# Masks of both fills first, then the score products of the two fills in turn

## The chip, the cores and the metric

The kernel runs on all 8 cores of one Trainium2 chip. Each core computes 4 of the 32 batches, with the same program. The metric is the device time in microseconds of the slowest core. The profile is that of core 6.

## The reference, cut to what matters

Four residual stages follow each other on x (32 batches, 256 rows, 256 columns): a Fourier attention, a quantised feed forward net, a causal attention of 16 heads with 16 columns each, and a mixture of 8 experts with a shared one. The change touches the third only:

```python
scores = jnp.einsum('bhqd,bhkd->bhqk', q, k) * scale
causal_mask = jnp.tril(jnp.ones((S, S), dtype=bool))
scores = jnp.where(causal_mask, scores, jnp.finfo(scores.dtype).min)
attn = jax.nn.softmax(scores, axis=-1)
out = jnp.einsum('bhqk,bhkd->bhqd', attn, v)
```

q comes from the layer norm of the second stage's output; k and v are the context itself.

## The kernel before, in words

A batch goes through stage a (Fourier attention, first part), f (its end, and the feed forward net), b (causal attention, gates) and e (9 experts, an `up` and a `down` product each). Every engine runs the same list of steps, `ORDER` (parsed into `SCHEDULE`), written out by hand, in which steps of several batches are mixed; each engine does its own part of each step, in that order, and semaphores join them. So an engine that waits in one step holds back all steps behind it. b0 to b3 below are the attention stages of the four batches.

All PSUM results are "fills" of 8 banks. `place_fills` gives the banks out round and round in the order of the list, so a fill waits (`wait_free`, on TensorE) until the fill 8 places before it has been drained by ScalarE or VectorE.

In the attention a head's query and key are padded to 64 partitions, so that the product of one head uses 64 of TensorE's 128 rows: fills of an even number have their operands in partitions 0 to 63, odd ones in 64 to 127. Scores are computed twice. The steps `max0` to `max5` make 12 fills `row_max`, two a step: a product of the identity with the mask writes the mask into the bank (start=True), the score products add to it, and VectorE takes the maximum of each row (`tensor_reduce`, L1424). Then `shift` transposes the queries again, now with the maximum in a spare column (L717 on TensorE; it waits for the last of the 12 reductions), and `exp0` to `exp5` make 12 fills `exp` without a mask, which ScalarE exponentiates (L923) and GpSimd masks (L1174). Fills 0 to 7 are wide, two heads with 256 columns each; fills 8 to 11 are narrow, four heads with 128 columns each.

Between `max` and `shift` the list puts other work that does not need the maxima: in b1 `down4` of an expert, in b2 `down1` and `nyquist` (12 tiny transposes, L770, whose result goes through ScalarE into a chain of small products on GpSimd, L1097 to L1109), in b3 `down3`. In b0 `nyquist` stands in the middle of the `max` steps. On VectorE the list has, in b1, the end of the step `ham3` and `spectrum` (L1282 to L1290) after the reductions; they feed the inverse transform on TensorE (L783, L785), which stands right after `shift`. In b2 they come later, beside the `exp` steps, with the same inverse transform behind them.

Of the kernel before, what the change touches and what calls it, by code (L numbers as in the profile page):

```python
# [14 lines left out]
P = 128  # L15
# [309 lines left out]
def attention_round(n):  # L325

    r, g = n // 4, n % 4
    return (g, [2 * r, 2 * r + 1], 256) if r < 2 else (g, [0, 1, 2, 3], 128)


def build(nc, x, ctx_in, gains, wq_t, wkv_t, bias_qkv, w1_t, b1, w2_t, b2, gate_t, lb,
# [6 lines left out]
    with ExitStack() as stack:  # L338
        def sb(name, shape, dt=F32):
            return stack.enter_context(nc.sbuf_tensor(name, shape, dt))  # L340

        def sem(name):
            return stack.enter_context(nc.semaphore(name))
# [7 lines left out]
        mask_sb = sb("mask_sb", [P, P], BF16)  # L351
        ident_sb = sb("ident_sb", [P, P])
        ident16_sb = sb("ident16_sb", [P, P], BF16)
# [88 lines left out]
        def psum(name):  # L442
# [7 lines left out]
        Bb = Fills("b", FILLS_B, banks, sem("s_b_full"),  # L450
                  {"act": sem("s_b_drained_act"), "dve": sem("s_b_drained_dve")})
# [165 lines left out]
        def _(pe):  # L617
            mm = nc.tensor.matmul

            def wait_free(stage, it, key):  # L620

                fill = BEFORE[stage, it, key]
                if fill is None:
                    return
                stage, it, key = fill
                if stage in FILLS_OF:
                    {"a": A, "f": Fr, "b": Bb}[stage].wait_drained(pe, it, key)
                elif stage == "p":
                    pe.wait_ge(s_prep_steps, 2)
                else:  # L630
                    pe.wait_ge(s_relu if key[0] == "up" else s_acc, it * ROUND + key[1] + 1)
# [14 lines left out]
            def scores(it, kind, n0):  # L646

                _, chunks, w = attention_round(n0)
                wide = len(chunks) == 2

                def start_masked(n):

                    ps = Bb.bank(it, (kind, n))[:, :]
                    if wide:
                        ps = ps.rearrange("p (h c) -> p h c", h=2)[:, :, 128:256]
                    else:
                        ps = ps.rearrange("p (h c) -> p h c", h=4)
                    mm(ps, ident16_sb[:], mask_sb[:].unsqueeze(1).broadcast_to([P, 2 if wide else 4, P]),  # L658
                       start=True, stop=False, skip_group_check=True)

                head, whole, late = slice(0, 128), slice(0, 256), slice(128, 256)
                if kind == "row_max":
                    rows, cols = (late, whole) if wide else (head, head)
                else:
                    rows, cols = (head, whole) if wide else (late, late)
                for n in (n0, n0 + 1):
                    g = n % 4
                    half = slice(64 * (g % 2), 64 * (g % 2) + 64)
                    wait_free("b", it, (kind, n))
                    if kind == "row_max":  # L670
                        start_masked(n)
                    for i, c in enumerate(chunks):
                        two = 2 * c + g // 2
                        queries, keys = q_t[half, two, :], k_t[half, it % BUFS, two, :]
                        left, right = (queries, keys) if kind == "row_max" else (keys, queries)
                        last = mm(Bb.bank(it, (kind, n))[:, i * w:(i + 1) * w], left[:, rows], right[:, cols],  # L676
                                  start=kind == "exp", stop=True, skip_group_check=True)
                    last.then_inc(Bb.s_full, 1)

            def mix(it):  # L680

# [145 lines left out]
            def stage_b(it, name):  # L827
# [5 lines left out]
                elif name.startswith("max"):  # L833
                    k = int(name[3])
                    A.wait_drained(pe, it, ("keys_T", 1))
                    Bb.wait_drained(pe, it, ("query_T", min(k // 2, 1)))
                    scores(it, "row_max", 2 * k)
                elif name == "shift":
                    Bb.wait_drained(pe, it, ("row_max", 11))
                    for n in range(2):  # L840
                        pad_transposes(it, Bb, "shifted_T", n, q_pad)
                elif name.startswith("exp"):
                    k = int(name[3])
                    Bb.wait_drained(pe, it, ("shifted_T", min(k // 2, 1)))
                    scores(it, "exp", 2 * k)
                elif name == "mix":
                    mix(it)
                elif name == "heads":
                    heads(it)
                elif name == "moe":  # L850
                    pe.wait_ge(s_y, it + 1)
                    wait_free("b", it, ("moe_T", 0))
                    for m in range(2):
                        for t in range(TILES):
                            last = nc.tensor.transpose(Bb.bank(it, ("moe_T", 0))[:, m * S + t * 128:m * S + (t + 1) * 128],
                                                       q_sb[:, t, m * 128:(m + 1) * 128], ident_sb[:])
                    last.then_inc(Bb.s_full, 1)
                elif name == "logits":
                    pe.wait_ge(s_const_late, 16 * N_LATE)
                    Bb.wait_drained(pe, it, ("moe_T", 0))  # L860
                    wait_free("b", it, ("logits", 0))
                    for t in range(TILES):
                        for m in range(2):
                            last = mm(Bb.bank(it, ("logits", 0))[:, t * E:(t + 1) * E],
                                      y_t[:, m, it % BUFS, t * 128:(t + 1) * 128], gate_sb[:, m, :],
                                      start=m == 0, stop=m == 1)
                    last.then_inc(Bb.s_full, 1)
# [725 lines left out]
```

## Time and profile before

| what | value |
|---|---|
| median of 2 runs | 369.45 us (369.17 to 369.73) |
| the profiled execution's own time | 366.42 us |
| its span, first to last instruction of the slowest core | 364.4 us |
| spans of the 8 cores | 359.4 to 364.4 us |
| mean granted TensorE clock of the cores | 0.920 to 0.932 |
| busy in the span | PE 83%, DVE 62%, PEld 59%, ACT 47%, POOL 38% |

PE is TensorE's matmuls, PEld its weight loads, DVE VectorE, ACT ScalarE, POOL GpSimd. A matmul record is longer than the time that the next one waits for it, since matmuls overlap in the array: what one costs is read from the starts of neighbours. The granted clock is 1.00 at 2.4 GHz and 0.50 at 1.2 GHz. The span is 2.0 us shorter than the execution's time; the medians of the runs are 3.0 us above that execution.

### The profile page before, as it was taken

What the parts mean: (1) busy time and instruction counts of PE and PEld (TensorE: products, weight loads), DVE (VectorE), ACT (ScalarE), POOL (GpSimd) and SP (SyncE); (2) the same over time, 40 slices, a digit from 0 to 9 for tenths busy, and PEclk for the clock granted to TensorE, in tenths of its full rate; (3) what the DMA queues carried; (4) which work ended last, traced back from release to release, by engine and by line L of the source; (5) the groups of instructions that cost most, each with busy time, mean ns of one, the idle gap of its engine ahead of it and who ended that gap; (6) DMA issues with size and microseconds to landing.
All of it is one profiled execution on the core that took longest, in us unless ns stands there. A gap on an engine that the chain in (4) does not pass through costs nothing.

```text
span 364.4 us, 5382 instructions; the slowest of 8 cores (359.4 to 364.4 us)
## 1 busy us (share of the span) xinstructions
PE 304.1 (83%) x1868; PEld 216.2 (59%) x1872; DVE 227.7 (62%) x569; ACT 170.6 (47%) x254; POOL 138.3 (38%) x400
## 2 busy tenths in 40 slices
PE   1864667497896987999979779969998999989996
PEld 0532343263444565856857456647786857778884
DVE  2249365738956869897566959984396594164322
ACT  2274074413275662442886434262476445823341
POOL 6704767311267780151741860274223100520000
PEclk9998586968589998999998899996999999999999
DMA  7999100000000000000000000000000000000000
GB/s 175 294 342 326 59 29 0 0 0 3 0 2 2 2 0 2 0 1 2 0 2 0 31 0 1 3 0 2 0 2 0 31 0 0 2 2 29 2 0 29
DMA packets 5963, 12.51 MB, mean 34 GB/s; under 512 B 1265, under 2 KB 4785, under 8 KB 5426
## 3 DMA queue, kind: packets, MB, share of 16 engines
q1 hardware_dynamic: 5938, 12.18, 10.6%
q8 instruction: 15, 0.25, 0.3%
q14 instruction: 10, 0.08, 0.1%
HBM read 11.13 MB, written 1.05 MB: 33 GB/s over the span
## 4 chain that ended last, share of the span: by engine, by line
PE 51%; DVE 18%; POOL 13%; issue 7%; ACT 6%; DMA 3%; SPq 1%; POOLq 0%; DVEq 0%; ACTq 0%
PE ps L882 14%; PE ps L891 13%; DVE q_pad L1424 4%; PE ps L676 4%; DMA probs<-in_w_t 3%; PE ps L783 3%; PE ps L823 2%; PE ps L694 2%; PE ps L717 2%; PE ps L785 2%; POOL st L1082 2%; PE ps L658 2%; SPq L581 1%; POOL st L514 1%; PE ps L807 1%
## 5 line engine op out<-in xcount | busy, mean ns | idle before, releaser
L891 PE MATMUL ps<-moe_sb,relu_sb 128*128 128x256 f32 x288 | 70.1, 388 | 0.0
L882 PE MATMUL ps<-y_t,moe_sb 128*128 128x256 f32 x288 | 68.5, 383 | 0.0
L891 PEld LDWEIGHTS ps<-moe_sb,relu_sb 128*128 128x128 f32 x288 | 54.6, 194 | 8.4 <-issue 0.6
L882 PEld LDWEIGHTS ps<-y_t,moe_sb 128*128 128x128 f32 x288 | 53.9, 191 | 8.3 <-issue 1.2
L1501 DVE SCALAR_TENSOR_TENSOR xacc<-ps,gate,xacc 128x256 f32<-128x256 f32 x64 | 27.9, 477 | 33.1 <-PE ps L891 32.9
L1032 ACT ACTIVATE relu_sb<-ps 128x512 f32<-128x512 f32 x36 | 21.6, 599 | 51.5 <-PE ps L882 51.3
L1174 POOL TENSOR_SCALAR_AFFINE_SELECT probs<-probs 128x256 f32<-128x256 f32 (+1 forms) x48 | 23.0, 505 | 36.8 <-ACT probs L923 35.9
L1424 DVE TENSOR_REDUCE q_pad<-ps 128x2 f16<-128x512 f32 (+1 forms) x48 | 29.1, 684 | 0.1
L923 ACT ACTIVATE probs<-ps 128x512 f32<-128x512 f32 x48 | 24.4, 613 | 9.2 <-PE ps L676 9.2
L923 ACT ACTIVATE q_t<-ps 128x1024 f16<-128x1024 f16 x16 | 15.5, 1018 | 22.3 <-PE ps L717 22.3
L639 PE MATMUL ps<-ident_sb 128*128 128x512 bf16 x62 | 18.5, 425 | 8.1 <-DVE identh_sb L1233 8.1
L1034 ACT ACTIVATE relu_sb<-relu_sb 128x512 f32<-128x512 f32 x36 | 22.7, 630 | 1.2
L676 PE MATMUL ps<-k_t,q_t 64*128 64x256 f16 (+1 forms) x128 | 20.0, 261 | 0.0
L1097 POOL TENSOR_TENSOR nyq_prod<-nyq 64x16 f32<-64x16 f32 x8 | 2.8, 349 | 45.1 <-ACT nyq L971 44.8
L783 PE MATMUL ps<-prod_sb,idft_sb 128*128 128x256 f32 x32 | 11.8, 503 | 9.6 <-POOL nyq_out L1109 6.9
L658 PE MATMUL ps<-mask_sb,ident_sb 128*128 128x256 bf16 (+1 forms) x48 | 16.3, 339 | 0.6 <-DVE q_pad L1424 0.4
L923 ACT ACTIVATE int_t<-ps 128x1024 bf16<-128x1024 bf16 (+1 forms) x12 | 10.6, 882 | 12.9 <-PE ps L816 8.9
L1368 DVE SCALAR_TENSOR_TENSOR hid<-ps,st,b_sb 128x512 f32<-128x512 f32 x16 | 11.3, 745 | 7.2 <-PE ps L807 7.2
L923 ACT ACTIVATE k_t<-ps 128x1024 f16<-128x1024 f16 x8 | 7.8, 1021 | 17.1 <-PE ps L717 17.1
L761 PE MATMUL ps<-wkv_sb,dc_t 128*128 128x512 f32 x32 | 15.0, 614 | 0.3 <-ACT dc_t L923 0.3
L639 PEld LDWEIGHTS ps<-ident_sb 128*128 128x128 bf16 x62 | 6.1, 108 | 14.6 <-DVE identh_sb L1233 8.1
L1082 POOL TENSOR_TENSOR st<-st,powers 128x2 f32<-128x2 f32 x20 | 14.3, 714 | 1.0
(185 smaller groups left out, 560.0 us busy)
## 6 DMA issues: line engine op xcount, KB each, us to landing
moe_sb<-in_moe_t SPq DMA_DIRECT2D x2, 2304.0 KB, 18.4
probs<-in_w_t SPq DMA_DIRECT2D x2, 1024.0 KB, 10.1
x_all<-in_x SPq DMA_DIRECT2D x4, 256.0 KB, 10.7
ctx_all<-in_ctx_in SPq DMA_DIRECT2D x4, 256.0 KB, 6.6
out_x<-xacc SPq DMA_DIRECT2D x4, 256.0 KB, 2.1
wkv_sb<-in_wkv_t SPq DMA_DIRECT2D x1, 512.0 KB
b_sb<-in_b SPq DMA_DIRECT2D x1, 512.0 KB, 10.9
dft_sb<-in_dft SPq DMA_DIRECT2D x1, 256.0 KB, 4.9
```

What stands on the lines that cost most here:

```text
L639: mm(banks[BANKS - 1][:, :], ident16_sb[:], ident16_sb[:].unsqueeze(1).broadcast_to([P, 4, P]), start=True, stop=True)
L658: mm(ps, ident16_sb[:], mask_sb[:].unsqueeze(1).broadcast_to([P, 2 if wide else 4, P]), start=True, stop=False, skip_group_check=True)
L676: last = mm(Bb.bank(it, (kind, n))[:, i * w:(i + 1) * w], left[:, rows], right[:, cols], start=kind == "exp", stop=True, skip_group_check= ...
L783: mm(o, idft_sb[:, part, c * 128:(c + 1) * 128], spec_out[:, part].rearrange("p c n -> p (c n)"), start=part == 0, stop=False)
L882: last = mm(up_ps[:, m * S:(m + 1) * S], moe1_sb[:, c, at + m * 128:at + (m + 1) * 128], y_t[:, c, u % BUFS, :], start=c == 0, stop=c == 1)
L891: last = mm(down_ps[:, t * 256:(t + 1) * 256], relu_sb[:, g % HIDDEN_BUFFERS, m, t * 128:(t + 1) * 128], moe2_sb[:, m, at:at + 256], start ...
L923: nc.scalar.activation(out_ap, in_ap, func, scale=scale).then_inc(ring.s_drained["act"], 1)
L1032: nc.scalar.activation(hidden, banks[BANK["e", u, ("up", k)]][:, :], ACT.Relu).then_inc(s_relu, 1)
L1034: nc.scalar.activation(hidden, hidden, ACT.Square).then_inc(s_sq, 1)
L1174: g.affine_select(out=diagonal, in_=diagonal, compare_op=ALU.is_ge, fill=0.0, base=0, pattern=[[0, len(chunks)], [1, 128]], channel_multip ...
L1424: drained(Bb, v.tensor_reduce(o, Bb.bank(it, ("row_max", n))[:, :].rearrange("p (h k) -> p h k", k=w), AX.X, ALU.max, negate=True))
L1501: last = v.scalar_tensor_tensor(sums, down_ps[:, n * 256:(n + 1) * 256], w, sums, ALU.mult, ALU.add)
```

## The change

`scores` makes one step (two fills). Before, each fill was written whole: wait for its bank, mask (row_max only), its products. Now both banks are waited for, with each mask right behind its wait; then the products alternate between the two fills, product i of the even fill, product i of the odd one; the two signals `s_full` sit on each fill's last product as before. The number and shapes of the instructions stay the same.

```diff
-                def start_masked(n):
-
-                    ps = Bb.bank(it, (kind, n))[:, :]
-                    ...
-                    mm(ps, ident16_sb[:], mask_sb[:].unsqueeze(1).broadcast_to([P, 2 if wide else 4, P]),
-                       start=True, stop=False, skip_group_check=True)
-
                 ...
                 for n in (n0, n0 + 1):
-                    g = n % 4
-                    half = slice(64 * (g % 2), 64 * (g % 2) + 64)
                     wait_free("b", it, (kind, n))
                     if kind == "row_max":
-                        start_masked(n)
-                    for i, c in enumerate(chunks):
+                        ps = Bb.bank(it, (kind, n))[:, :]
+                        if wide:
+                            ps = ps.rearrange("p (h c) -> p h c", h=2)[:, :, 128:256]
+                        else:
+                            ps = ps.rearrange("p (h c) -> p h c", h=4)
+                        mm(ps, ident16_sb[:], mask_sb[:].unsqueeze(1).broadcast_to([P, 2 if wide else 4, P]),
+                           start=True, stop=False, skip_group_check=True)
+                last = {}
+                for i, c in enumerate(chunks):
+                    for n in (n0, n0 + 1):
+                        g = n % 4
+                        half = slice(64 * (g % 2), 64 * (g % 2) + 64)
                         two = 2 * c + g // 2
                         queries, keys = q_t[half, two, :], k_t[half, it % BUFS, two, :]
                         left, right = (queries, keys) if kind == "row_max" else (keys, queries)
-                        last = mm(Bb.bank(it, (kind, n))[:, i * w:(i + 1) * w], left[:, rows], right[:, cols],
-                                  start=kind == "exp", stop=True, skip_group_check=True)
-                    last.then_inc(Bb.s_full, 1)
+                        last[n] = mm(Bb.bank(it, (kind, n))[:, i * w:(i + 1) * w], left[:, rows], right[:, cols],
+                                     start=kind == "exp", stop=True, skip_group_check=True)
+                for n in (n0, n0 + 1):
+                    last[n].then_inc(Bb.s_full, 1)
```

## Rows read from the trace of the kernel before

**Rows 1.** Stretches (max stages): us, busy PE PEld DVE ACT POOL, granted clock, DMA.
```profile
85.40:96.60 11.20, 9.87 (x56) 3.97 (x56) 11.06 (x25) 1.09 (x3) 3.86 (x19) 0.67 0.00 1
157.26:165.95 8.69, 8.69 (x53) 4.26 (x51) 8.62 (x17) 1.37 (x3) 3.77 (x15) 1.00 0.00 1
222.78:231.47 8.69, 8.69 (x53) 4.26 (x51) 8.35 (x23) 1.96 (x4) 0.00 (x0) 1.00 0.00 1
293.66:302.35 8.69, 8.69 (x53) 4.26 (x51) 8.45 (x20) 1.90 (x3) 0.00 (x0) 1.00 0.00 0
```

**Rows 2.** Timeline of PE in b3: start, duration, operation, tiles, form, count.
```profile
293.66 0.27 PE L658 MATMUL ps<-mask_sb,ident_sb 128*128 128x256 bf16 x1
293.87 0.39 PE L676 MATMUL ps<-k_t,q_t 64*128 64x256 f16 x2
294.19 0.28 PE L658 MATMUL ps<-mask_sb,ident_sb 128*128 128x256 bf16 x1
...
301.71 0.39 PE L658 MATMUL ps<-mask_sb,ident_sb 128*128 128x512 bf16 x1
302.03 0.39 PE L676 MATMUL ps<-k_t,q_t 64*128 64x128 f16 x4
302.35 1.99 PE L891 MATMUL ps<-moe_sb,relu_sb 128*128 128x256 f32 x8
304.18 1.06 PE L717 MATMUL ps<-identh_sb,q_pad 128*128 128x128 f16 x16
```

**Rows 3.** Timeline of DVE in b3.
```profile
296.53 7.26 DVE L1424 TENSOR_REDUCE q_pad<-ps 128x2 f16<-128x512 f32 x12
```

**Rows 4.** Timeline of PE in b1: exp2, exp3 and exp4, and what follows.
```profile
174.50 0.85 PE L676 MATMUL ps<-q_t,k_t 64*128 64x256 f16 x16
175.28 1.99 PE L891 MATMUL ps<-moe_sb,relu_sb 128*128 128x256 f32 x8
```

**Rows 5.** Timeline of DVE in b1.
```profile
159.84 7.26 DVE L1424 TENSOR_REDUCE q_pad<-ps 128x2 f16<-128x512 f32 x12
...
168.41 0.28 DVE L1290 TENSOR_TENSOR prod_sb<-mat_q 128x128 f32<-128x128 f32 x1
```

**Rows 6.** Timeline of PE in b1: shift and the inverse transform.
```profile
167.78 1.06 PE L717 MATMUL ps<-identh_sb,q_pad 128*128 128x128 f16 x16
168.79 1.10 PE L783 MATMUL ps<-prod_sb,idft_sb 128*128 128x256 f32 x4
```

**Rows 7.** Timeline in b2; in brackets the idle time before, and its releaser.
```profile
233.40 0.55 PE L770 MATMUL ps<-ident_sb,nyq_row 1*64 1x1 f32 x12
...
234.05 0.90 PEld L717 LDWEIGHTS ps<-identh_sb,q_pad 128*128 128x128 f16 x16 [0.19 <-DVE q_pad L1424]
...
234.24 0.21 POOL L1097 TENSOR_TENSOR nyq_prod<-nyq 64x16 f32<-64x16 f32 x1 [17.19 <-ACT nyq L971]
```

**Rows 8.** Timeline in b0: the first transposes of shift.
```profile
96.66 1.14 PE L717 MATMUL ps<-identh_sb,q_pad 128*128 128x128 f16 x9 [0.93 <-DVE q_pad L1424]
```

**Rows 9.** Timeline in b2, beside the exp steps.
```profile
240.15 2.50 DVE L1283 TENSOR_TENSOR mat_q<-prod_sb 128x128 f32<-128x128 f32 x1
...
240.66 2.25 POOL L1174 TENSOR_SCALAR_AFFINE_SELECT probs<-probs 128x256 f32<-128x256 f32 x6
...
244.44 0.89 PE L783 MATMUL ps<-prod_sb,idft_sb 128*128 128x256 f32 x3 [2.79 <-issue]
```

**Rows 10.** Timeline of DVE in b0, the same operation.
```profile
101.91 0.50 DVE L1283 TENSOR_TENSOR mat_q<-prod_sb 128x128 f32<-128x128 f32 x1
```

**Rows 11.** Busy time by stretch, columns as in Rows 1.
```profile
205.20:208.60 3.40, 3.22 (x19) 2.35 (x17) 3.33 (x11) 1.62 (x2) 3.06 (x9) 0.50 0.02 5
213.86:216.58 2.72, 0.00 (x1) 0.03 (x1) 0.74 (x2) 1.23 (x2) 2.12 (x10) 1.00 0.00 0
216.58:222.70 6.12, 6.12 (x40) 5.40 (x41) 4.24 (x13) 3.48 (x4) 0.47 (x1) 1.00 0.01 1
246.10:252.90 6.80, 6.80 (x30) 4.86 (x30) 3.19 (x8) 2.06 (x4) 2.29 (x5) 0.50 0.01 2
```

More of the change, by code:

```diff
@@ L649, in scores @@
                 wide = len(chunks) == 2
-                def start_masked(n):
-                    ps = Bb.bank(it, (kind, n))[:, :]
[L654 to L657, printed above, removed]
-                    mm(ps, ident16_sb[:], mask_sb[:].unsqueeze(1).broadcast_to([P, 2 if wide else 4, P]),
-                       start=True, stop=False, skip_group_check=True)
                 head, whole, late = slice(0, 128), slice(0, 256), slice(128, 256)
```

## The prediction

> **What bounds the kernel now.** I read the spans and clocks of the cores first, then the busy time of the stretches in which the change has work, then the timelines of PE and DVE in them. By the page PE is the busiest engine, with 83% of the span, so time taken off PE looks like time taken off the kernel. The four max stages say otherwise. In b1, b2 and b3 PE is busy for all of the 8.69 us, but DVE for 8.35 to 8.62 of them too; in b0 PE has gaps and DVE has none to speak of [rows 1]. In b3 the 12 reductions run back to back for 7.26 us, to 303.79 [rows 3], which is 0.605 us a fill, and PE starts the shift, the first step that needs them, at 304.18 [rows 2]. DVE is thus 0.39 us ahead of PE there. In b2 the shift's weight loads wait for the last reduction already [rows 7], in b0 for 0.93 us [rows 8]. In b1 the reductions end at 167.10 and the shift starts at 167.78, but the next PE step is the inverse transform at 168.79 [rows 6], whose last input DVE finishes at 168.69 [rows 5]. So in all four stages VectorE is the bound, or nearly, behind a busy PE, and its reductions start when VectorE's own earlier work ends.
>
> **The step gets shorter on PE.** Now a wide fill takes 0.53 us: 0.21 from mask to products, 0.32 for two products and the change back to a mask [rows 2]. A narrow fill takes 0.64 (0.32 and 0.32). What two masks in a row cost no row shows. At best the second streams at once behind the first; the mask's 0.21 holds the streaming of 256 columns and a change from 128 rows to 64. Two 256 column products take 0.32 with their change back, so I put 0.11 on each half of that change and 0.11 on the streaming: second mask 0.11 wide, 0.21 narrow; at worst 0.21 and 0.32. What the alternating products cost is shown by the exp fills, which have no masks between them: 8 products with 256 columns and 8 with 128 took 0.78 us from the first start to the next step's start [rows 4]. One after another, at 0.11 and 0.055, they would need 1.32 us. So two fills on different row halves already run side by side, even issued fill by fill. The second fill's products then cost nothing. New wide step: 0.11 + 0.21 + 0.32 = 0.64 against 1.06, 0.42 less; narrow 0.21 + 0.32 + 0.32 = 0.85 against 1.28, 0.43 less. At worst (masks do not overlap, products do) 0.32 each. For 24 steps that is 10 us of PE time at best, 7.7 at worst, of which 2.5 us (at worst 1.9) fall before each shift.
>
> **The exp steps: nothing.** [Rows 4] shows them side by side before the change. The Trainium skill ("TensorE: Matmul & The Clock Gate", Part 3, on packing small matmuls) says that matmuls start and end strictly in program order and that those on distinct row groups run together. By that rule only neighbours could pair, a wide exp step would drop from three slots of 0.11 to two and a narrow one from seven of 0.055 to four, and the 24 steps would give back 3.1 us of PE time; the row speaks against that, since 0.78 us leaves no slot unpaired. The one new wait, for both banks before the first product, holds a fill back by at most one drain, and what is queued behind it on PE needs both fills issued anyway: zero.
>
> **What the shorter max steps are worth.** b3: PE reaches the shift at 301.7 instead of 304.18, waits for 303.79, and starts it some 0.05 us later: 0.35 us gained, 2.1 us of idle made. Everything behind it hangs on that shift, so the 0.35 reaches the end. b1: the shift moves up by 0.6 us, but the inverse transform still waits for 168.69: gain 0.1 at most, taken as 0; idle 1.9 us before the shift and 0.7 behind it. b0: the shift waited already, gain 0. The full signal of a step's first fill comes about 0.1 us later; DVE is behind PE in each stage, so nobody waits for it. b2: the shift itself gains 0. But the nyquist transposes stand before it, and they need only PE: they move up by what PE has saved minus its waits for banks, which now go at DVE's pace (each of the last three steps needs a fill 8 places back drained, 0.605 us a fill); I get 1.3 us. GpSimd's chain starts 0.8 us behind the transposes' start [rows 7], so it too starts 1.3 us earlier. That matters. In b2 the chain is late, the masks of exp pile up behind it and then run six in a row for 2.25 us, and the DVE operation beside them takes 2.50 us [rows 9]; in b0, where the masks come one by one, the same operation takes 0.50 [rows 10]. The inverse transform, 2.79 us of PE idle, waits for that DVE chain [rows 9]. With GpSimd 1.3 us or more earlier the pile mostly goes: up to 2.0 us gained, on the path. Bounds 0 (if other VectorE operations are held instead) and 2.0; I take 1.9, as one mask at a time is the pattern of b0. The Trainium skill ("SBUF — State Buffer", on the two sides of the memory) says that VectorE with two SBUF inputs and GpSimd lock one port pair for an instruction, the other being blocked; rows 9 agree, the 2.50 ending with the run of masks.
>
> **The clock.** The idle that I make is not free. After the 2.79 us of idle in b2 the granted clock is 0.50 for the stretch 246.10 to 252.90; elsewhere another stretch of 3.40 us has 0.50; yet after 2.72 us of idle at 213.86 it stayed at 1.00 [rows 11]. A fall of 3.4 us costs 1.7 us where PE is the bound, the one after the inverse transform 3.4. I expect new falls behind the idle of 2.1 us in b3 and of 2.6 in b1, at even odds each, where PE is the path again: 0 to 3.4 us together; taken as one fall, 1.7.
>
> **Sum.** -0.35 - 1.9 + 1.7 = -0.55 us. On the profiled execution that is 365.9. The median of the runs lies 3.0 us above that execution, and falls of the clock that differ by core and run are my guess for the difference; I apply the sum to the median: 369.45 - 0.55 = 368.9. By its own bounds this case lies between 367.3 and 370.5.
>
> **Rivals.**
> - *The pile goes and the clock stays up.* No new falls, and with less idle before the inverse transform half of the 6.80 us stretch at 0.50 goes too: -0.35 - 1.9 - 1.7 gives 365.5. For it: the direct path from nyquist to GpSimd. Against: the same change makes PE idle in b1 and b3.
> - *Slower: idle turns into half clock.* PE in the max stage then works for 0.64 of each 1.21 us that DVE needs for two fills. If the clock falls in b1 and b3, and in b2 early enough that down1 runs at half speed and nyquist comes no earlier, the sum is -0.35 + 3.4: 372.5. It decides at the shift of b1 (167.1 to 172): if the inverse transform there runs at 0.50, this has begun. For it [rows 11] and that the slowest of 8 cores counts, each with falls of its own. Against: 2.72 us without a fall.
> - *The full gain.* If VectorE were not the bound, all 10 us: 359.5. Against it every row of DVE above.
> - *The change does not shorten the step*: the array changes rows at each product, or masks and products still follow one by one. Then nothing moves: 369.4.
>
> **How the numbers follow.** Forecast 0.42, pile gone 0.25, half clock 0.23, full gain 0.04, no shorter 0.06. The range, 365.0 to 373.0, takes in the forecast, the last case and the times of the two middle rivals with 0.5 us to spare for their own bounds (how long a fall lasts); it leaves out the full gain and some 0.1 beyond these ends. About 2% is what a measurement of this kernel can tell from no change, that is below 362.1 or above 376.8: faster 0.05 (the full gain, and a little of the pile), slower 0.02, the rest within.
>
> **What would show it.** Right: in the max steps of the changed kernel two masks, then the products, a wide step of 0.64 us; the 12 reductions still 7.26 us and starting where they did; the shift of b2 and b3 waiting for q_pad L1424, in b3 some 2 us; the transposes L770 of b2 about 1.3 us further ahead of the shift and the DVE operation of 2.50 us shorter. Wrong: reductions with gaps between them, or starting earlier (then DVE was not the bound); a step of 1.0 us (no overlap); L1283 or its neighbours still at 2 us or more; a granted clock of 0.50 right behind the shifts of both b1 and b3 (the slower rival) or of 1.00 at both and after the inverse of b2 (the faster one).

## The result, and the profile after

The changed kernel takes 366.12 us in the median, against 368.0 for the kernel before on the same chip. The ratio is 0.9946, with a 95% interval of 0.9928 to 0.9964: about 2.0 us less, which is real and well under 2%. Repeated on another chip it gave 0.9967 (0.9938 to 0.9996). All ratios, intervals and counts of cores here leave out runs and cores of which one half of the chip had been slowed (a lower granted clock), which is why medians of some runs below lie far above 370.

The profiled execution took 364.37 us (before 366.42), with a span of 362.4 (364.4). The shares of busy time are almost those of before (PE 82% against 83%, DVE 63% against 62%).

The change can only be read stretch by stretch. Lines stand 2 lower than before: masks L663, score products L673, `shift` L715, inverse transform L781, reductions L1422.

**The shorter step, and what it leaves.** The timeline of PE in b2 of the changed kernel, core 0 (start, duration, operation, tiles, form, count; in brackets idle before and its releaser); these lines answer to [rows 2] and [rows 7]:

```profile
221.52 0.38 PE L663 MATMUL ps<-mask_sb,ident_sb 128*128 128x256 bf16 x2
221.83 0.39 PE L673 MATMUL ps<-k_t,q_t 64*128 64x256 f16 x4
222.16 0.39 PE L663 MATMUL ps<-mask_sb,ident_sb 128*128 128x256 bf16 x2
...
226.22 0.28 PE L663 MATMUL ps<-mask_sb,ident_sb 128*128 128x256 bf16 x1 [0.67 <-DVE q_pad L1422]
...
228.11 0.59 PE L663 MATMUL ps<-mask_sb,ident_sb 128*128 128x512 bf16 x2
228.63 0.40 PE L673 MATMUL ps<-k_t,q_t 64*128 64x128 f16 x8
228.96 1.99 PE L889 MATMUL ps<-moe_sb,relu_sb 128*128 128x256 f32 x8
230.88 0.55 PE L768 MATMUL ps<-ident_sb,nyq_row 1*64 1x1 f32 x12
...
232.80 1.07 PE L715 MATMUL ps<-identh_sb,q_pad 128*128 128x128 f16 x16 [1.37 <-DVE q_pad L1422]
...
241.73 1.10 PE L781 MATMUL ps<-prod_sb,idft_sb 128*128 128x256 f32 x4 [1.34 <-issue]
```

A wide step takes 0.64 us from start to start (0.31 for two masks, 0.33 for four products), where two fills took 1.06. A narrow one takes 0.85 (0.52 and 0.33). PE soon has to wait for a bank that a reduction must drain (0.67), and again for the last reduction before `shift` (1.37). The transposes of `nyquist` start 1.92 us ahead of `shift`, against 0.65 in [rows 7].

The timeline of DVE on the same core, b2, and that of POOL:

```profile
225.47 7.27 DVE L1422 TENSOR_REDUCE q_pad<-ps 128x2 f16<-128x512 f32 x12
234.39 3.20 DVE L544 TENSOR_TENSOR prod_sb<-mat_q,key_value 128x256 f32<-128x256 f32 x8
...
237.63 0.89 DVE L1276 TENSOR_TENSOR prod_sb<-prod_sb 128x512 f32<-128x512 f32 x1
...
239.79 0.48 DVE L1281 TENSOR_TENSOR mat_q<-prod_sb 128x128 f32<-128x128 f32 x1
```

```profile
231.72 0.20 POOL L1095 TENSOR_TENSOR nyq_prod<-nyq 64x16 f32<-64x16 f32 x1 [15.94 <-ACT nyq L969]
...
235.96 0.68 POOL L1107 TENSOR_TENSOR nyq_out<-nyq,ident_sb 64x256 f32<-64x256 f32 x1
237.56 3.39 POOL L1172 TENSOR_SCALAR_AFFINE_SELECT probs<-probs 128x256 f32<-128x256 f32 x6 [0.92 <-ACT probs L921]
```

The 12 reductions still take 7.27 us. Counted from b2's `max0`, GpSimd's chain starts at 10.20 us (231.72 - 221.52), before at 11.46 (234.24 in [rows 7], 222.78 in [rows 1]), so 1.26 us earlier. Before, GpSimd reached the exp masks when four of the six exponentials were done, and ran the six masks back to back in 2.25 us [rows 9]. Now it waits for the first exponential (the 0.92 us), and the six masks take 3.39 us, 0.42 to 0.85 each, in turns with VectorE's operations; the DVE operation of 2.50 us takes 0.48. But its neighbours grew. Of the kernel before, the timeline of DVE on core 6:

```profile
235.65 2.79 DVE L544 TENSOR_TENSOR prod_sb<-mat_q,key_value 128x256 f32<-128x256 f32 x8
238.47 0.70 DVE L1278 TENSOR_TENSOR prod_sb<-prod_sb 128x512 f32<-128x512 f32 x1
```

The eight multiplications now take 3.20 us, since one of them takes 0.83 beside GpSimd's `nyq_out` (L1107), and two later operations went from 0.70 and 0.68 to 0.89 each beside the first masks.

**By stretches.** Each mark is the start of a step's first matmul, read from PE's timelines; the end is that of PE's last matmul. Core 0 shows the usual case, core 6 the other one. Times in us.

| stretch | core 0 before | after | core 6 before | after |
|---|---|---|---|---|
| b0 `max0` to b1 `max0` | 71.9 | 71.5 | 71.8 | 69.9 |
| b1 `max0` to inverse | 11.5 | 11.5 | 11.5 | 12.8 |
| inverse to b2 `max0` | 53.9 | 53.9 | 54.0 | 57.6 |
| b2 `max0` to inverse | 21.6 | 20.2 | 21.7 | 19.5 |
| inverse to b3 `max0` | 49.2 | 46.2 | 49.2 | 46.2 |
| b3 `max0` to `shift` | 10.5 | 10.2 | 10.5 | 10.2 |
| `shift` to end | 56.7 | 56.7 | 56.7 | 56.8 |

A "fall" of the clock is here a stretch with a granted clock of 0.50. Cores come in two patterns of where the clock falls in b0 and b1; the kernel before had both, so core 6's first two rows (-1.9 and +1.3) are such a swap and not the change. Where a fall ends 3 to 5 us ahead of b2's `max0`, b2 is shorter: 21.0 us before (cores 1, 2 and 4), 19.5 now (cores 5 and 6). So b2 gives 1.4 to 1.5 us in either pattern.

In b0 `shift` comes 11.2 us behind `max0` in both kernels. In b1 it moves up by 0.6 us, but the inverse stays at 11.5. In b3 it waits for the last reduction and comes 0.33 us earlier; the timeline of PE of the changed kernel, core 0:

```profile
298.08 1.07 PE L715 MATMUL ps<-identh_sb,q_pad 128*128 128x128 f16 x16 [2.06 <-DVE q_pad L1422]
```

The rest is the clock. A part of it, the 0.4 us of core 0's first row, lies in b0 behind `shift`: the fall there lasts from 91.6 to 101.8 instead of 88.6 to 102.2. The busy time by stretch of core 0 behind b2's inverse, first of the kernel before, then of the changed one (stretch, length, busy PE PEld DVE ACT POOL, granted clock, DMA):

```profile
245.60:249.00 3.40, 3.40 (x22) 2.10 (x21) 0.67 (x1) 0.25 (x1) 0.00 (x0) 0.50 0.03 5
279.70:283.10 3.40, 3.40 (x19) 2.53 (x19) 1.14 (x4) 2.06 (x3) 0.00 (x0) 0.50 0.22 77
```

```profile
245.60:249.00 3.40, 3.40 (x16) 3.02 (x17) 3.15 (x10) 1.87 (x4) 2.63 (x6) 1.00 0.00 0
```

Before, five of eight cores fell to 1.2 GHz behind b2's inverse, for 3.4 us and again at 279, or once for 6.8 us as in [rows 11]; this costs them 3.0 us (49.2 against 46.2). After the change none does. Against this, two of eight cores, 5 and 6, now fall behind b1's `shift`. The stretch of core 5:

```profile
168.60:175.30 6.70, 6.69 (x19) 3.88 (x20) 1.91 (x7) 0.97 (x2) 1.80 (x4) 0.50 0.00 0
```

Core 0 has 1.00 in the same place (167.6 to 174.4). The fall makes the way to b2's `max0` 3.7 us longer (57.6 against 53.9), of which 0.7 comes back in b2 (19.5 against 20.2). These two cores set the time (spans of the cores of the changed kernel):

```profile
core 0: 358.4 us, clock 0.937
...
core 5: 362.4 us, clock 0.925
core 6: 362.2 us, clock 0.929
```

Core by core the spans went from 0.1 us longer (core 4) to 5.2 shorter (core 0). The kernel gained 2, because its time is that of the slowest.

### The profile page after: what moved, and what is told of

It reads as the page before. It is cut to its first block and busy times, and to the rows that moved or that the text cites. A ratio compares the mean times of both kernels' runs of the same rounds, so it can differ in the third digit from the quotient of the medians.

```text
span 362.4 us, 5386 instructions; the slowest of 8 cores (358.4 to 362.4 us)
## 1 busy us (share of the span) xinstructions
PE 296.1 (82%) x1872; PEld 212.5 (59%) x1872; DVE 227.0 (63%) x569; ACT 170.2 (47%) x254; POOL 137.5 (38%) x400
## 3 DMA queue, kind: packets, MB, share of 16 engines
HBM read 11.13 MB, written 1.05 MB: 34 GB/s over the span
## 5 line engine op out<-in xcount | busy, mean ns | idle before, releaser
L1172 POOL TENSOR_SCALAR_AFFINE_SELECT probs<-probs 128x256 f32<-128x256 f32 (+1 forms) x48 | 23.8, 521 | 35.5 <-ACT probs L921 34.3
L1422 DVE TENSOR_REDUCE q_pad<-ps 128x2 f16<-128x512 f32 (+1 forms) x48 | 29.2, 685 | 0.7 <-PE ps L673 0.7
L781 PE MATMUL ps<-prod_sb,idft_sb 128*128 128x256 f32 x32 | 12.7, 535 | 8.8 <-POOL nyq_out L1107 6.7
L715 PE MATMUL ps<-identh_sb,q_pad 128*128 128x128 f16 x128 | 10.1, 242 | 10.3 <-DVE q_pad L1422 7.4
L715 PEld LDWEIGHTS ps<-identh_sb,q_pad 128*128 128x128 f16 x128 | 8.8, 110 | 12.2 <-DVE q_pad L1422 8.5
L663 PE MATMUL ps<-mask_sb,ident_sb 128*128 128x256 bf16 (+1 forms) x48 | 12.5, 322 | 3.6 <-DVE q_pad L1422 2.7
```

Of the source, the lines that this page charges most:

```text
L715: last = nc.tensor.transpose(tp[:, c, t * 128:(t + 1) * 128], pad[:, at:at + 2, :].rearrange("p h j -> p (h j)"), identh_sb[:])
L781: mm(o, idft_sb[:, part, c * 128:(c + 1) * 128], spec_out[:, part].rearrange("p c n -> p (c n)"), start=part == 0, stop=False)
L1172: g.affine_select(out=diagonal, in_=diagonal, compare_op=ALU.is_ge, fill=0.0, base=0, pattern=[[0, len(chunks)], [1, 128]], channel_multip ...
L1422: drained(Bb, v.tensor_reduce(o, Bb.bank(it, ("row_max", n))[:, :].rearrange("p (h k) -> p h k", k=w), AX.X, ALU.max, negate=True))
```

## The experiments

The theory to test: PE's step is shorter because the masks stand together; the exp steps give nothing; VectorE bounds the max stages; b2 gains because GpSimd's masks no longer meet VectorE's chain; and new idle costs clock in b1. Each rival denies one of these.

**1. Masks together, products fill by fill** (loops swapped):

```diff
-for i, c in enumerate(chunks):
-    for n in (n0, n0 + 1):
+for n in (n0, n0 + 1):
+    for i, c in enumerate(chunks):
         last[n] = mm(...)
```

> Half of the change alone: both masks first, then the products fill by fill, not in turn. Theory S (fills on different row halves run side by side whatever their order in the program; the whole gain is that the two masks stand together): a wide max step takes the same 0.64 us as in the changed kernel and a narrow one 0.85, and the time is the changed kernel's, ratio to before about 0.995. Rival T (only neighbours in the program pair, so the turn matters): a wide step takes 0.75 us, a narrow one 1.0, the exp steps as before; the ratio still lies near 0.995 to 1.000, since VectorE is the bound, so here the length of the step in the trace decides.

The timeline of PE in b2, core 2:

```profile
221.90 0.38 PE L663 MATMUL ps<-mask_sb,ident_sb 128*128 128x256 bf16 x2
222.22 0.40 PE L673 MATMUL ps<-k_t,q_t 64*128 64x256 f16 x4
222.54 0.39 PE L663 MATMUL ps<-mask_sb,ident_sb 128*128 128x256 bf16 x2
```

Again 0.64 us a wide step, and b2 from `max0` to the inverse 20.2 us. So grouping the masks makes the whole difference and the alternation of products none. The median was 377.42 us against 374.62. There is no ratio: two runs count, 366.8 and 366.5 us, beside six of the kernel before with 368.0 to 369.5, so this verdict is mainly the trace's. Five of its eight cores fell behind b1's `shift`.

**2. The new form in the exp steps only:**

```diff
+def scores(it, kind, n0):
+    (scores_joint if kind == "exp" else scores_whole)(it, kind, n0)
```

> The products in turn in the exp steps only; the max steps are written fill by fill as before. Theory S: nothing changes, ratio 1.000 within its interval, and exp2 to exp4 of b1 take 0.78 us from their first start to the next step's, as before. Rival T: each wide exp step is 0.11 us shorter and each narrow one 0.16, up to 3.1 us in all on TensorE, ratio down to 0.992.

The timeline of PE in b1, core 3, exp2 to exp4:

```profile
173.49 0.83 PE L707 MATMUL ps<-q_t,k_t 64*128 64x256 f16 x16
174.26 1.99 PE L926 MATMUL ps<-moe_sb,relu_sb 128*128 128x256 f32 x8
```

0.77 us against 0.78 in [rows 4], and every stretch of the max and exp steps stays as before (b2 21.6 on core 3). The median was 373.15 us, the ratio 0.9957 (0.9914 to 0.9999). Its interval just leaves out 1, but no such stretch of the trace is shorter. In its profile two of six cores fell behind b2's inverse, where the kernel before had five of eight; whether such luck makes the 0.4% one profile does not show.

**3 and 4. Only b2, and all but b2** (`if it == 2` and `if it != 2` for the choice above):

> The change in the third batch's attention (b2) alone. My theory: nearly all of the gain arises there, because its nyquist transposes move up and GpSimd's chain with them; the stretch from the first mask of b2 to the inverse transform behind it shrinks from 21.6 us to about 20.2, and the granted clock no longer falls behind that transform. Ratio about 0.994, or a little better than the whole change, because b1 makes no idle time. Rival (the gain is spread over the stages by the shorter steps): a third or a quarter of it, ratio about 0.998.

> The change in b0, b1 and b3, and not in b2. My theory: about 0.3 us gained at the shift of b3, and on some cores a fall of the clock behind the shift of b1 that costs up to 3.4 us; ratio 0.999 to 1.004. Rival (gain spread over the stages): three quarters of the gain, ratio about 0.996.

Only b2: 364.87 us, ratio 0.9887 (0.9853 to 0.9922), the lowest median of this study, some 4 us under the kernel before. In its trace b2 takes 20.2 us in the common pattern (core 4: 222.5 to 242.7) and 19.5 in the other (cores 2, 3 and 5), and no core falls in b1; on cores 2 and 3 a fall at 278 us remains and costs 1.6. All but b2: 377.58 us, ratio 1.0124 (1.0058 to 1.019), some 4.6 us slower by two runs, and worse than expected. It has the costs without the gain: b2 takes 21.6 us in the common pattern, 6 of 8 cores fall behind b2's inverse, 5 behind b1's `shift`, and 5 behind b3's. The last shows on core 1, the timeline of PE and the stretch:

```profile
300.02 1.55 PE L752 MATMUL ps<-identh_sb,q_pad 128*128 128x128 f16 x16 [2.04 <-DVE q_pad L1459]
301.37 3.18 PE L917 MATMUL ps<-y_t,moe_sb 128*128 128x256 f32 x8
```

```profile
300.40:303.80 3.40, 3.40 (x19) 2.95 (x17) 0.34 (x1) 1.94 (x2) 0.00 (x0) 0.51 0.00 0
```

The eight products that take 1.99 us at full clock take 3.18, and `shift` to the mix 13.8 us instead of 12.2. The two ratios multiply to 1.001, while the whole change has 0.9946: the parts do not add. Behind b3's `shift` five cores fall here, with an idle time of 2.04 us, and none in two profiles of the changed kernel, with 2.06. What decides it no run here shows.

**5. `nyquist` earlier, without the change** (the list of the kernel before):

```diff
-e1 down1
 a3 nyquist
+e1 down1
```

> The kernel before, its steps written fill by fill, with one line of the order moved: the third batch's nyquist transposes stand ahead of down1 instead of behind it, 1.9 us earlier on TensorE. Theory N (the gain comes from GpSimd's chain starting earlier and no longer piling up on the exp masks): nearly the whole gain of the change without the change; from the first mask of b2 to the inverse transform 21.6 becomes about 20.2 us, the clock does not fall behind the transform; ratio 0.989 to 0.994, as with the change in b2 alone. Rival M (the gain comes from the shorter max steps themselves): ratio 1.000.

372.57 us in the median, ratio 0.9839 (0.9705 to 0.9974). Core 5, the timelines of DVE and POOL in b2:

```profile
240.20 0.48 DVE L1283 TENSOR_TENSOR mat_q<-prod_sb 128x128 f32<-128x128 f32 x1
...
231.46 0.21 POOL L1097 TENSOR_TENSOR nyq_prod<-nyq 64x16 f32<-64x16 f32 x1 [15.27 <-ACT nyq L971]
...
237.96 3.40 POOL L1174 TENSOR_SCALAR_AFFINE_SELECT probs<-probs 128x256 f32<-128x256 f32 x6 [2.15 <-ACT probs L923]
```

With no score step touched, moving 12 tiny transposes ahead of one `down` product gives 0.48 us instead of 2.50, b2 20.2 us (221.9 to 242.1) and 46.2 from the inverse to b3's `max0`, without a fall; so on all eight cores. The ratio rests on two runs of each kernel. b2's gain needs no shorter step: in the changed kernel it is the earlier `nyquist`, and the shorter steps are only the means.

That the fall behind the inverse vanishes goes with it. In the kernel before and in runs 2 and 4 PE idles 2.3 to 2.8 us ahead of b2's inverse, and 13 of 22 cores fall behind it; in the changed kernel (twice) and in runs 1, 3, 5 and 11 it idles 1.35 us, and none of 36 does.

**6. `nyquist` later, with the change** (`a3 nyquist` behind `b2 shift`):

> The changed kernel with those transposes put behind the shift of b2. Theory N: GpSimd's chain starts about 0.9 us later than in the kernel before, so a pile of exp masks forms again and a VectorE operation beside it takes 2 us or more; the stretch from the first mask of b2 to the inverse transform goes back to 21.6 us or more, and the ratio to 1.005 to 1.02, as with the change everywhere but in b2. Rival M: ratio as the changed kernel, 0.995.

376.43 us; the ratio, 0.9831 (0.9607 to 1.0056), decides nothing. The expectation of a stall missed: b2 took 20.5 us on core 7. Its timelines, DVE, POOL and PE:

```profile
239.31 0.28 DVE L1281 TENSOR_TENSOR mat_q<-prod_sb 128x128 f32<-128x128 f32 x1
...
240.37 0.29 DVE L1288 TENSOR_TENSOR prod_sb<-mat_q 128x128 f32<-128x128 f32 x1
...
241.61 0.61 POOL L1107 TENSOR_TENSOR nyq_out<-nyq,ident_sb 64x256 f32<-64x256 f32 x1
242.18 1.48 POOL L1172 TENSOR_SCALAR_AFFINE_SELECT probs<-probs 128x256 f32<-128x256 f32 x4
...
242.51 1.10 PE L781 MATMUL ps<-prod_sb,idft_sb 128*128 128x256 f32 x4 [1.05 <-POOL nyq_out L1107]
```

The chain starts 2.5 us later than in the kernel before, not 0.9, and the masks pile up only at 242.18, when VectorE's part had ended at 240.66. So "earlier is better" was too simple. What costs is a pile of masks that meets VectorE's chain. Behind it the pile is cheap, and then the inverse waits 1.05 us for GpSimd instead.

**7. Shorter reductions, before and after:** the row maximum is taken over the first half of the columns of each score fill only; the rest of the computation is the same.

```diff
-... .rearrange("p (h k) -> p h k", k=w), AX.X,
+... .rearrange("p (h k) -> p h k", k=w)[:, :, 0:w // 2], AX.X,
```

> The kernel before with each row maximum taken over the first half of its columns only (so its result is not the reference's): the 48 reductions take about 0.42 us instead of 0.68, 0.34 instead of 0.605 from one to the next. Theory D (VectorE bounds the max stages): TensorE, at 1.06 us a step, is now the bound there; each stage gains at most the lead it had, 0.4 us in b3 and 0 to 0.6 in the others (b2 and b0 more, where the shift waited), ratio 0.990 to 1.000.

> The changed kernel with the same halved reductions. Theory D: with VectorE out of the way the shorter steps reach the path: the shift of b3 comes 1.5 to 2.4 us earlier after its first mask than in the kernel before with halved reductions, and the stretches of b1 and b2 gain too; ratio to the kernel before 0.975 to 0.985, at least 1% below its partner. Rival (TensorE's steps were on the path all along): no more distance between the two kernels with halved reductions than between the two with whole ones, 0.5%.

The medians were 381.92 and 377.74 us; the first has a ratio of 0.988 (0.9666 to 1.0095), the second none. The traces decide. Old form, core 5, b3, DVE then PE (`max0` at 291.5):

```profile
299.69 0.43 DVE L1424 TENSOR_REDUCE q_pad<-ps 128x4 f16<-128x256 f32 x1 [0.22 <-PE ps L676]
...
302.06 1.06 PE L717 MATMUL ps<-identh_sb,q_pad 128*128 128x128 f16 x16
```

New form, core 6, b3 (`max0` at 285.9), and DVE in b2:

```profile
288.77 4.13 DVE L1422 TENSOR_REDUCE q_pad<-ps 128x2 f16<-128x256 f32 x12
...
293.87 1.06 PE L715 MATMUL ps<-identh_sb,q_pad 128*128 128x128 f16 x16
```

```profile
233.30 2.52 DVE L1286 TENSOR_TENSOR prod_sb<-mat_q 128x256 f32<-128x256 f32 x1
```

With short reductions the old form still needs 10.5 us to `shift`, so nothing of the 0.4 that was allowed for b3: PE was the later one there, and now it is the reductions that wait, for PE. The new form needs 8.0. So the 2.5 us of PE time that the prediction counted per batch exist; with reductions of 0.605 us a fill they are worth 0.3, since PE was only some 0.4 us behind VectorE. In b2 the same pair gives 21.0 and at most 19.0, in b1 11.4 and 9.6.

The last line shows more. Here GpSimd's chain starts 8.9 us behind `max0`, earlier than in the changed kernel (10.2), and yet a VectorE operation is held for 2.52 us. For `shift` and the exp steps have moved up too: the chain starts 0.4 us behind `shift`, where in the changed kernel it starts 1.1 us ahead of it, and in the kernel before 0.2 behind. So what counts is the lead of `nyquist` over `shift`, and in b2 the stall is back once the reductions are short.

**8 and 9. Fill the new idle:** in b1, b2 and b3 (8), and in b1 and b3 (9), an `up` product moves ahead of `shift`, and the following ones one place up; e.g. b3:

```diff
-e2 down3
+e2 down3 up5
 b3 shift
-e2 up5
+e2 down4
 b3 exp0 exp1
-e2 down4
+e2 up6
```

> The changed kernel, with the idle time ahead of each shift filled: in b1, b2 and b3 the next expert product (up6, up3, up5; 1.8 us each) is moved ahead of the shift, and the ones behind it move up one place. My theory (the shorter steps left TensorE waiting for VectorE there, 1.4 to 2.1 us a stage, and the waiting also lets the clock fall): 1.2 to 1.8 us gained in b3 and in b1, 0 to 1.4 in b2, and no fall of the clock right behind the shifts; 3 to 5 us below the changed kernel, ratio to the kernel before 0.980 to 0.987. Rival (ScalarE's drains, now behind one more relu and square, become the bound of the exp steps): the shift's idle time reappears behind it, ratio 0.992 to 1.000.

> The same in b1 and b3 only; b2 as in the changed kernel. My theory: 2.4 to 3.6 us below the changed kernel, ratio 0.984 to 0.989; better than the other if moving up3 delays the shift of b2 and with it the exp steps, worse if b2 gains too.

In all three batches: 373.88 us, ratio 1.0141 (1.0119 to 1.0163), slower. In two: 381.21 us, no ratio. Both missed, at one place in b1, and run 8 at a second one in b2. Run 9, core 2, the timeline of PE in b1 and b3, and that of DVE in b1:

```profile
181.82 3.46 PE L889 MATMUL ps<-moe_sb,relu_sb 128*128 128x256 f32 x8 [4.69 <-DVE xacc L1499]
...
302.51 1.07 PE L715 MATMUL ps<-identh_sb,q_pad 128*128 128x128 f16 x16 [0.34 <-DVE q_pad L1422]
...
309.81 1.97 PE L889 MATMUL ps<-moe_sb,relu_sb 128*128 128x256 f32 x8 [0.75 <-ACT probs L921]
314.13 2.81 PE L692 MATMUL ps<-probs,v_all 128*32 128x256 f32 x64 [0.63 <-POOL probs L1172]
```

```profile
179.46 0.88 DVE L1357 TENSOR_SCALAR centred<-centred,st 128x256 f32<-128x256 f32 x2 [4.04 <-POOL st L1089]
```

In b1 `down6` waits 4.69 us for a bank. With the rotation this bank is that of `down5`, 8 fills before it, and VectorE drains `down5` only behind the step `int1` (at 180.8), which has itself waited 4.04 us for GpSimd; in the old order the fill 8 places before was one of `exp`, which ScalarE drains. The clock then falls behind that wait (3.46 us for eight products). In b2 of run 8 PE waits 3.65 us ahead of `exp3` (core 0, from 245.64), all eight cores fall behind that for 10 us or more, and the way from the inverse to b3's `max0` takes 50.1 to 51.7 us instead of 46.2. In b3 the rotation does what it should: 0.34 us of idle before `shift` instead of 2.06. But `shift` to the mix shrinks only from 12.2 to 11.6 us, since PE then waits for ScalarE (0.75) and GpSimd (0.63). Of 2 us of idle given work, 0.5 comes back.

**10. The changed kernel once more**, beside a kernel before of 375.09 us:

> The changed kernel on the same chip as the two versions that build on it: ratio 0.9946 as first measured, within 0.003.

368.83 us, ratio 0.9967 (0.9938 to 0.9996), an interval that overlaps the first. Four of eight cores fell behind b1's `shift`, where the first profile had two.

**11. The new form in b2 and b3, with the rotation in b3:**

> A version built from the findings: the change in b2 and b3 only (b0 and b1 as before, so no idle time and no fall of the clock at the shift of b1), and in b3 the rotation of e9, in which up5 fills the idle time ahead of the shift. From e3 (the change in b2 alone, 0.989) and the stretches measured since: 0.3 us less from the first mask of b3 to its shift and 0.5 us less from there to the attention's output, 0.8 us in all, ratio 0.985 to 0.989. Rival: b3 adds nothing measurable, ratio 0.989 to 0.991, since ScalarE's exponentials set the pace behind the shift; or the shorter steps of b3 bring the fall of the clock back, 0.993.

378.62 us against 383.77, without a ratio: not settled. Its cores 4 to 7 show each part where it was put: b2 20.2 us (19.5 on core 7), b3 10.2 to `shift` and 11.6 to the mix, no fall in b1. Whether this beats "only b2" in total stays open.

## Why the prediction was right or wrong

The forecast was 0.55 us less, 368.9 against 369.45, a ratio of 0.9985; measured is 0.9946 and 2.0 us less. The direction and the range held, but the size came from terms that missed in both directions (below). That the total lies well inside the range is in part luck: on the two slowest cores a loss and a gain at the clock, some 3 us each, cancel. The bounds of the sum were also added wrongly: 0 to 2.0 in b2 and 0 to 3.4 for the clock give 367.1 to 372.5, not 367.3 to 370.5.

- **The shorter step**: right to the digit, 0.64 wide and 0.85 narrow, and run 1 shows that the grouped masks alone make it. Its "at best" case was the true one: the second mask starts 0.11 us behind the first.
- **The exp steps at nothing**: right, 0.77 us (run 2) against 0.78. By the program order that the Trainium skill states ("TensorE: Matmul & The Clock Gate", Part 3), the alternation would have given the 3.1 us that the prediction worked out; the trace does not agree, since the 16 products of exp2 to exp4 in b1 take 0.77 us in turn and 0.78 fill by fill.
- **VectorE bounds the max stages**: right. Reductions 7.27 us, idle before b3's `shift` 2.06 us (forecast 2.1), its gain 0.33 (0.35), none in b0 and b1 up to the inverse. In b1 the idle was 1.53 us before `shift` and 0.57 behind it (forecast 1.9 and 0.7). Run 7 shows the bound by lifting it.
- **b2's gain of 1.9 us**: the mechanism was right, the size not. `nyquist` moved up by 1.27 us (1.3), and the stalled operation fell to 0.48 (0.50). But the term took the pattern of b0 for the one operation and left its neighbours alone. With GpSimd earlier, its work meets other operations: one multiplication beside `nyq_out` and two sums beside the first masks lengthened by 0.41, 0.19 and 0.21 us in core 0 of the changed kernel against core 6 of the one before, 0.8 together. 2.0 less 0.8 is 1.2; the rest of the chain gives 0.2 more, as its last two operations now take 0.28 us each, behind the masks (before 0.49 and 0.48), and the path shortened by 1.45. Two readings of the prediction were also loose. The operation of 2.50 us does not end with the run of masks but 0.26 us before it (242.65 against 242.91), and it starts beside `nyq_out`, 0.5 us ahead of the masks. And in b0 the masks do not come one by one: six of them take 2.85 us with gaps of at most 0.05, and VectorE's operations run in turns with them. Run 5 gives the gain by another edit.
- **The clock at +1.7 us**: this step failed. It had one new fall of 3.4 us, in b1 or b3. What came was a fall in b1 on two cores of eight, twice as long (6.8 us) and dearer (3.7 us, of which 0.7 comes back), and none in b3. And it left out that less idle ahead of b2's inverse would end the fall there, on five cores of eight, for 3.0 us; I had put this into the rival "the pile goes", and at 1.7. On the six cores without a fall in b1 the clock is a gain or nothing; on the two with it the loss, 3.0 net, eats up the gain of 3.0, and these two set the time.

So the result lies between the forecast and that rival (365.5, or 3.95 less). The slower rival began at the place where it was to be looked for, b1's `shift`, on two cores, but not in b3, and it did not reach b2.

What the trace of before could have told: five cores fell behind b2's inverse and three (1, 4, 7) did not, and their difference of 3.0 us is the price of that fall. The prediction costed the clock from one core's trace. That b1 would fall could not be read there. That it is the new form in b1 which does it rests on a count: the profiles with it and with b1's list unchanged (the changed kernel twice, runs 1, 4 and 6) have the fall on 17 of 34 cores, those with the old form in b1 (before, runs 2, 3, 5 and 11) on 0 of 30. The idle was not set by itself, so this is a strong association and not an isolated cause.

## What to carry to other kernels

Time taken off the busiest engine is worth only its lead over the next one. Find that lead at the step that waits for both, here 0.4 of 2.5 us in b3, and then ask which other work moves up with it, since here the side effect on `nyquist` was worth five times the direct one (1.45 us in b2 against 0.33 in b3). Price the clock from every core's trace at the same step, and apply a shortening only to those batches where it pays: the change in b2 alone was 0.989 of the kernel before, in all batches 0.995.

## What the runs showed of the hardware

- Mask to mask, or product to product of the same half, takes 0.11 us at 256 columns (in the changed kernel 221.52 to 221.63 and 221.83 to 221.95). From a 128 row mask to a 64 row product it takes 0.21 and back 0.20, so each change costs some 0.10 us more. With the masks grouped a wide step has two such changes fewer, and its second fill's products run beside the first's: about 0.2 us each, together the 0.42.
- Fills on the two row halves ran side by side whether their products alternated (0.77 us) or not (0.78). In the kernel before, the products of exp2 to exp4 start in pairs, 0.01 to 0.02 us apart, though each fill's were written together (two of them have started by 174.55 us, four by 174.65).
- A run of GpSimd work held a single VectorE operation for 2.50 us, from within `nyq_out` to within the sixth mask, where away from GpSimd's masks it takes 0.28 (run 6) and in turns with them 0.48 to 0.50. The Trainium skill ("SBUF — State Buffer", on the two sides of the memory) names the lock as one of an instruction; here the loser waited for five masks in a row. Why GpSimd goes on alone in a pile and in turns otherwise no run here shows.
- The same program showed the fall in b1 on some cores and not on others, with the same idle before it: 1.53 us before `shift` and 0.57 before the inverse on core 0 and on core 6. The timeline of PE of the changed kernel, core 0, then core 6:

```profile
165.95 1.07 PE L715 MATMUL ps<-identh_sb,q_pad 128*128 128x128 f16 x16 [1.53 <-DVE q_pad L1422]
167.59 1.10 PE L781 MATMUL ps<-prod_sb,idft_sb 128*128 128x256 f32 x4 [0.57 <-issue]
```

```profile
166.54 1.07 PE L715 MATMUL ps<-identh_sb,q_pad 128*128 128x128 f16 x16 [1.53 <-DVE q_pad L1422]
168.18 2.04 PE L781 MATMUL ps<-prod_sb,idft_sb 128*128 128x256 f32 x4 [0.57 <-issue]
```

The four products take 1.10 us on the one and 2.04 on the other. The cores differ earlier, in b0. The stretch there, core 6, then core 0:

```profile
113.40:116.80 3.40, 3.40 (x27) 3.31 (x26) 1.49 (x5) 1.94 (x2) 2.97 (x8) 0.50 0.01 2
```

```profile
113.40:116.80 3.40, 2.22 (x23) 1.91 (x21) 2.00 (x6) 2.46 (x3) 2.99 (x8) 1.00 0.00 0
```

In the two profiles of the changed kernel and in runs 1 and 4, 16 of 32 cores show such a stretch, starting at 113 to 116 us, and exactly those 16 fell behind b1's `shift`; ten cores with the old form in b1 show it too, at 112 to 117 (1 and 4 of the kernel before, eight in runs 2, 3, 5 and 11), and did not fall in b1. So in these profiles the fall in b1 comes where the new form and the earlier fall come together. How the one leads to the other no run here shows.
